# The order of a threshold search among the other work of a tile

**Trace summary.** One profiled execution on the slowest core, in us unless ns is written; L12 is line 12 of the kernel. 1 busy time (PEld: TensorE's weight loads), 2 busy tenths in 40 slices (PEclk: granted clock), 3 DMA queues, 4 the chain that ended last, 5 costly groups with the idle time before them and its releaser, 6 DMA issues.

```text
span 711.3 us, 10668 instructions
## 1 busy us (share of the span) xinstructions
PE 631.7 (89%) x3136; PEld 489.0 (69%) x3136; DVE 519.8 (73%) x1414; ACT 305.9 (43%) x520; POOL 195.3 (27%) x230
## 2 busy tenths in 40 slices
PE   6898999898998998998898977789999999998795
PEld 5686787786787787787787755557676676665462
DVE  5876587576576576577576586778989989898576
ACT  6644524524524534434434424434444444433116
POOL 0522110110111111111111101356455564644405
PEclk9999999999999999999999997899999999999888
DMA  9401001001001000001001022443243332321006
GB/s 356 171 0 31 15 16 30 15 16 30 15 15 29 15 15 29 15 15 29 15 15 30 0 57 88 105 123 90 60 97 81 88 88 59 91 58 31 0 1 236
DMA packets 20335, 40.40 MB, mean 57 GB/s; under 512 B 3952, under 2 KB 4848, under 8 KB 20304
## 3 DMA queue, kind: packets, MB, share of 16 engines
q1 hardware_dynamic: 20304, 40.04, 19.5%
HBM read 23.25 MB, written 4.19 MB: 39 GB/s over the span
## 4 chain that ended last, share of the span: by engine, by line
DVE 42%; issue 23%; PE 18%; ACT 9%; POOL 4%; DVEq 2%; DMA 1%; ACTq 1%; POOLq 0%; SPq 0%
ACT side L1374 5%; DVE spec L1103 4%; DVE search L906 3%; DVE cand L927 3%; PE ps L422 3%; DVE eights L923 3%; PE ps L423 3%; DVE cand L919 3%; PE ps L424 3%; DVE picked L1121 2%; DVE below L914 2%; PE ps L595 2%; ACT s L1344 2%; DVE top L1110 2%; DVE stl L985 2%
## 5 line engine op out<-in xcount | busy, mean ns | idle before, releaser
L1374 ACT ACTIVATE side<-mag,search 128x1376 int8<-128x1376 f32 x64 | 92.3, 1443 | 163.5 <-DVE search L894 122.6
L422 PE MATMUL ps<-wdh,sth 128*128 128x512 f32 (+1 forms) x176 | 76.1, 432 | 0.0
L423 PE MATMUL ps<-wdl,sth 128*128 128x512 f32 (+1 forms) x176 | 73.5, 418 | 0.0
L424 PE MATMUL ps<-wdh,stl 128*128 128x512 f32 (+1 forms) x176 | 73.4, 417 | 0.0
L1561 POOL TENSOR_TENSOR stl<-x_all,sth 128x512 fp32r<-128x512 f32 x15 | 19.9, 1330 | 183.0 <-ACT sth L1339 183.0
L422 PE MATMUL ps<-wgh,sth 128*128 128x512 f32 (+1 forms) x180 | 68.7, 382 | 0.0
L422 PE MATMUL ps<-wuh,xsh 128*128 128x512 f32 (+1 forms) x180 | 68.0, 378 | 0.0
L423 PE MATMUL ps<-wgl,sth 128*128 128x512 f32 (+1 forms) x180 | 67.2, 373 | 0.0
L424 PE MATMUL ps<-wgh,stl 128*128 128x512 f32 (+1 forms) x180 | 66.9, 372 | 0.0
L424 PE MATMUL ps<-wuh,xsl 128*128 128x512 f32 (+1 forms) x180 | 66.7, 371 | 0.0
L423 PE MATMUL ps<-wul,xsh 128*128 128x512 f32 (+1 forms) x180 | 66.5, 370 | 0.0
(11 more groups left out here) (216 smaller groups left out, 1576.0 us busy)
## 6 DMA issues: line engine op xcount, KB each, us to landing
vhat<-vhat SPq DMA_DIRECT2D x32, 256.0 KB, 3.6
x_all<-xT_dram SPq DMA_DIRECT2D x16, 256.0 KB, 2.6
x_all<-x_dram SPq DMA_DIRECT2D x16, 256.0 KB, 2.8
cx<-ctx_in_dram SPq DMA_DIRECT2D x16, 256.0 KB, 2.7
khat<-khat SPq DMA_DIRECT2D x32, 128.0 KB, 2.3
out_dram<-tout SPq DMA_DIRECT2D x16, 256.0 KB, 2.0
x_all<-w_gateT_dram SPq DMA_DIRECT2D x4, 688.0 KB, 6.1
x_all<-w_upT_dram SPq DMA_DIRECT2D x4, 688.0 KB, 6.3
```

Source lines behind the costliest of these rows:

```text
L422: nc.tensor.matmul(out_ap, lhsT=a[0], rhs=b[0], start=start, stop=False)
L423: nc.tensor.matmul(out_ap, lhsT=a[0], rhs=b[1], start=False, stop=False)
L424: return nc.tensor.matmul(out_ap, lhsT=a[1], rhs=b[0], start=False, stop=stop)
L1374: nc.scalar.activation(side[:], mag[:, p], ACT.Sign, bias=thr[:], scale=-1.0, accum_out=balance[:]).then_inc(balanced, 1)
```

**Starting point.**

| what | value |
| --- | --- |
| time, median of 3 runs | 713.87 us (713.15 to 713.88) |
| the profiled execution | 713.13 us, span 711.3 us |
| mean granted TensorE clock | 0.96 |
| TensorE busy with matmuls | 631.7 us (89%) |
| VectorE busy | 519.8 us (73%) |
| ScalarE busy | 305.9 us (43%) |
| GpSimd busy | 195.3 us (27%) |

**Reference program.**

```python
def _L0_attn_ref(x, w_gate, w_up, w_down):        # x is (32, 64, 512), I = 1376
    s = silu(einsum('bsh,ih->bsi', x, w_gate))
    k = int(0.5 * I)
    _, idx = top_k(-abs(s), k)                    # the k smallest magnitudes of each row
    s = s.at[rows, idx].set(0.0)
    s = s * einsum('bsh,ih->bsi', x, w_up)
    return einsum('bsi,hi->bsh', s, w_down)
x = layernorm(x + _L0_attn_ref(x, ...))
x = layernorm(x + autocorrelation(x, ctx, ctx))
x = layernorm(x + ffn(x, ...))
```

**Patch.** VectorE starts the search of tile n directly behind the replacement of tile n-1, and the statistics, the far check and the sparse product of tile n-1 stand between its rounds. The count of the search's last threshold moves from the next iteration to the end of its own. The three subtractions of turned blocks stand behind the last round. ScalarE weighs all four rounds before it copies turned blocks, and in the first iteration the casts of weights and the low halves stand in a new order. The last tile with a next one has an order of its own (`soon`).

```diff
@@ TensorE, iteration1
                 up(1)
-                up(2)
                 if late:
                     count_far()
+                up(2)
@@ VectorE, iteration1
                     dve.wait_ge(balanced, n * len(DAMP) + k + 1)
+                    if k == 0:
+                        wait(dve, far_counted, n)
...
+                def search_count():
+                    dve.wait_ge(moved, (n + 1) * (len(DAMP) + 1))
+                    nc.vector.tensor_scalar(below[:], mag[:, p], thr[:], float(-AIM), ALU.is_le, ALU.add,
+                                            accum_out=miss[:]).then_inc(end_step, 1)
+                    dve.wait_ge(end_step, n * END_STEPS + 1)
+                    nc.vector.tensor_scalar(far[:], miss[:], miss[:], SLACK2, ALU.mult, ALU.is_gt).then_inc(far_known, 1)
...
                     end = Steps(dve, end_step, t, END_STEPS)
-                    dve.wait_ge(moved, (t + 1) * (len(DAMP) + 1))
+                    end.k = 1
                     wait(dve, st_done, t * 3)
-                    end.did(nc.vector.tensor_scalar(below[:], mag_t, thr[:], float(-AIM), ALU.is_le, ALU.add, accum_out=miss[:]))
                     end.settle()
-                    wait(dve, far_counted, t)
-                    nc.vector.tensor_scalar(far[:], miss[:], miss[:], SLACK2, ALU.mult, ALU.is_gt).then_inc(far_known, 1)
...
+                search_end()
+                search_start()
+                if d:
+                    norm1_stats()
+                search_move(0)
+                exact_search()
+                search_move(1)
+                sparsify()
+                search_move(2)
+                soon = isinstance(n, int) and n == NT - 1
+                if soon:
+                    split_sparse(0)
                 times_up(0)
-                if a and not first:
-                    search_move(0)
-                times_up(1)
-                if a and not first:
-                    search_move(1)
-                times_up(2)
-                split_sparse(0)
-                if a:
-                    search_move(2)
-                split_sparse(1)
-                if a:
-                    search_move(3)
+                if not soon:
+                    times_up(1)
+                    times_up(2)
+                search_move(3)
+                if soon:
+                    norm1_apply()
+                    split_sparse(1)
+                    times_up(1)
+                    times_up(2)
+                search_count()
+                if not soon:
+                    split_sparse(0)
+                    split_sparse(1)
                 split_sparse(2)
-                if d and late:
+                if d and not soon:
                     norm1_apply()
@@ ScalarE, iteration1
                     weigh(1)
                     weights(2 * KD + 1)
-                if gate_next and not (isinstance(n, int) and n == 0):
+                    weigh(2)
+                if not a or isinstance(n, int) and n == NT - 1:
+                    copy_st(0)
+                if first:
+                    split_x(1)
+                    weights(2 * KD + 2)
+                if a:
+                    weigh(3)
...
+                elif gate_next:
                     split_x(n + 1)
...
+                    copy_st(0)
+                    copy_st(1)
                     silu(n + 1, 1 - p)
...
+                    copy_st(2)
                     magnitude(n + 1, 1 - p)
@@ GpSimd, iteration1
                 if isinstance(n, int) and n == 0:
+                    pool.wait_ge(piece_lo, 2 * KD)
                     low_piece(2 * KD)
```

More of the change, by code:

```diff
@@ L1017, in norm1_apply @@
                                             ALU.subtract, ALU.mult).then_inc(x1_ready, 1)
-                last = isinstance(n, int) and n == NT
-                if c:
+                if isinstance(n, int) and n == NT:
                     search_end()
-                if last:
                     iteration2(*FIRST2[0])
-                if d:
                     norm1_stats()
-                if c:
                     exact_search()
                     sparsify()
-                late = a and not (isinstance(n, int) and n == NT - 1)
-                if d and not late:
                     norm1_apply()
-                if last:
                     iteration2(*FIRST2[1], beside=split_sparse)
                     return
-                if a:
+                if not a:
+                    norm1_stats()
+                    norm1_apply()
+                    return
+                if isinstance(n, int) and n == 0:
+                    split_late(LATE[1])
                     search_start()
-                first = isinstance(n, int) and n == 0
-                if first:
-                    split_late(LATE[1])
+                    split_late(LATE[2])
                     search_move(0)
-                    split_late(LATE[2])
                     search_move(1)
@@ L1045, in iteration1 @@
                     dve.wait_ge(exact_in, 16 * 2)
-                times_up(0)
-                if a and not first:
-                    search_move(0)
-                times_up(1)
-                if a and not first:
-                    search_move(1)
-                times_up(2)
-                split_sparse(0)
-                if a:
-                    search_move(2)
-                split_sparse(1)
-                if a:
-                    search_move(3)
+                    times_up(0)
+                    times_up(1)
[3 more added lines that the diff above has]
+                    search_count()
+                    return
+                search_end()
+                search_start()
+                if d:
+                    norm1_stats()
+                search_move(0)
+                exact_search()
+                search_move(1)
+                sparsify()
+                search_move(2)
+                soon = isinstance(n, int) and n == NT - 1
+                if soon:
+                    split_sparse(0)
+                times_up(0)
+                if not soon:
+                    times_up(1)
+                    times_up(2)
+                search_move(3)
+                if soon:
+                    norm1_apply()
+                    split_sparse(1)
+                    times_up(1)
+                    times_up(2)
+                search_count()
+                if not soon:
+                    split_sparse(0)
+                    split_sparse(1)
                 split_sparse(2)
-                if d and late:
+                if d and not soon:
                     norm1_apply()
@@ L1387, in iteration1 @@
                     return
+                first = isinstance(n, int) and n == 0
                 if gate_next:
@@ L1394, in iteration1 @@
                     weights(2 * KD + 1)
-                if gate_next and not (isinstance(n, int) and n == 0):
-                    split_x(n + 1)
[L1397 to L1407, removed]
-                    silu(n + 1, 1 - p)
[L1409 to L1417, removed]
-                    magnitude(n + 1, 1 - p)
-                    weights(*range(2 * KD + 4, PIECES))
+                    weigh(2)
[6 more added lines that the diff above has]
+                    weigh(3)
+                if first:
+                    weights(2 * KD + 3)
+                    silu(1, 1)
+                    weights(2 * KD + 4)
+                    magnitude(1, 1)
+                    weights(2 * KD + 5)
+                elif gate_next:
+                    split_x(n + 1)
+                    copy_st(0)
+                    copy_st(1)
+                    silu(n + 1, 1 - p)
+                    copy_st(2)
+                    magnitude(n + 1, 1 - p)
+                else:
+                    copy_st(1)
+                    copy_st(2)
+                    if a:
+                        act.wait_ge(dft_in, 16)
+                        nc.scalar.copy(dfts[0][:], dft_raw[:]).then_inc(dft_hi, 1)
+                        split_x1(0, 0)
             def split_x1(m, p):
```

**Estimate beforehand.** The search chain through VectorE and ScalarE was taken to bound the kernel. At 25.3 to 26.1 us a tile against 26.8, it saves 10 to 20 us over 14 or so tiles; 9 taken gave 705 us, between 695 and 717.

**Outcome.** Change in run time: -4.2%.

The changed kernel takes 683.45 us (median of 4 runs, 682.66 to 684.28) against 713.51 us for the kernel before, run beside it: a ratio of 0.958, with a 95% interval of 0.9563 to 0.9596. That is 30 us faster, far outside the predicted range. The profiled execution has a span of 682.3 us against 711.3 us, and a mean granted TensorE clock of 0.971 against 0.96.

A forecast was written before the change was run, and what follows sets the result against it.

The forecast's parts named there:

- What bounds the kernel: In steady tiles the VectorE-ScalarE search chain sets the pace, 27.6 us between replacements; TensorE waits for a turned block's last subtraction.
- The mechanism: Statistics, far check and sparse product, 4.4 us, move into the rounds' waits; part returns ahead of the first subtraction.
- The sum of the new chain: Per full-clock tile: 14 to 14.7 us to the first subtraction's end, about 6 us for two blocks, 5.3 us for the replacement.
- The discount for the clock: Of 10 to 20 us saved, 9 taken: in tiles at clock 0.94, matmuls between the blocks lie bare on the chain.
- The ceiling of 1.7 us a tile: TensorE is busy 25.2 to 25.3 us of each 27 us window, so only about 1.7 us is open to reordering.
- The way to the other side: TensorE's wait at the second turned block grows, clock falls in most tiles: about 27.5 us each, 722 us; slower has chance 0.22.

**Why the prediction was wrong.**

The main cause is the early start of the search. The kernel before ran the statistics of the layer norm, the far check and the sparse product of tile n-1, 4.4 us together on VectorE, ahead of the search of tile n, and then had VectorE idle while ScalarE weighed the threshold. The change puts that work into those waits, and a steady tile takes 24.66 us instead of 26.70 us. With the early start kept and the turned blocks put between the rounds again the kernel took 678.8 us, against 683.5 us with the whole change and 713.5 us before. With the early start undone and the blocks left in a group it took 764.1 us, part of it from a lower clock. The two parts don't simply add up: copying the blocks in a group costs 5 us behind the early start (683.5 against 678.8 us) and 50 us without it (764.1 against 714.2 us).

- **What bounds the kernel: right.** The prediction named the search chain through VectorE and ScalarE, with TensorE waiting for the subtraction of a turned block. TensorE's idle time in front of the turned blocks, as ended by those subtractions, fell from 35.9 to 12.5 us. Once the chain is shorter, TensorE's own work of 24.4 us a tile is nearly as long as it.
- **The mechanism: right in direction.** The 4.4 us go into the rounds' waits, and as much is given back ahead of the first subtraction, because all rounds, the products and the count now come there; in return they no longer stand behind it. The first subtraction ended 13.86 us behind the replacement instead of 13.40 us, and what follows it to the end of the next replacement took 10.8 us instead of 14.2 us (13.0 us in the tile before it, at full clock).
- **The sum of the new chain: too long, and the larger part of the miss.** Forecast were 14 to 14.7 us to the end of the first subtraction, about 6 us for the two other blocks, and 5.3 us for the replacement, 25.3 to 26.1 us in all (the terms add up to 26.0). Measured were 13.86, 5.49 and 5.34 us, 24.7 us. A threshold move takes 1.32 us instead of 0.23 us, as feared, yet the first term is still below its lower figure. The 6 us were set against 8.7 us from a tile at the lower clock; in the tile before it, at full clock, that stretch was already 7.5 us. The excess is 0.6 to 1.4 us a tile, 8 to 20 us over 14 tiles, and 14 us at the middle of the sum.
- **The discount for the clock: wrong in its mechanism.** The sum gave 10 to 20 us, and the prediction kept only 9 of them because some tiles ran TensorE at a lower clock and the matmuls between the blocks would lie bare on the chain: some 6 us off the middle of the sum. The matmuls do lie on the chain, but it treated the low clock as given. In the kernel before, the clock fell behind four of TensorE's waits, of 1.90 to 2.19 us. The change cuts the wait to 0.23 to 0.31 us, and all steady tiles run at 1.00. Filling most of the wait in the kernel before with matmuls whose result is not used, and changing nothing else, brought 708.4 us against 714.2 us, a gain of 2 to 7 us by its interval. So the clock added to the gain, where the prediction had it take from it.
- **The ceiling of 1.7 us a tile: wrong.** It was the most that any reordering could save, taken from TensorE's busy time of 25.2 to 25.3 us in two windows of 27 us. But the tile at full clock took 26.44 us, so its window holds more than one tile, and in the other window the matmuls at the lower clock counted as work. With the early start kept and the blocks between rounds a tile takes 24.43 us and TensorE is busy for nearly all of it, so 26.70 - 24.43 = 2.3 us a tile were open. The measured 2.04 us lie above the ceiling.
- **The way to the other side** (a longer wait at the second turned block, with the clock falling in most tiles) is real, though not in this kernel. With the early start undone and the grouped blocks kept, TensorE waited 3.39 to 4.78 us there, the clock fell to 0.50 behind such a wait, and a tile took 30.8 us on average.
- **The two other parts that were undone** bring nothing. With rounds put back between the blocks the kernel took 678.8 us, 4.7 us less than with the change whole, and with the order of casts put back it took 682.1 us, with an interval that overlaps the changed kernel's (ratios of 0.9533 to 0.9565 and 0.9563 to 0.9596).

The Trainium skill's page "TensorE: Matmul & The Clock Gate" (Part 1: The HAM clock gate) says that the reduced clock is the default state and that activity releases it, with two levels, 1.2 and 2.4 GHz. The windows agree: 1.00 while TensorE is fed, 0.50 to 0.52 behind the waits it fell after, and 1.00 again once matmuls have run. With the wait filled, the steady tiles of the kernel before all ran at 1.00: here the lower clock hung on the wait, though not every wait as long was followed by it.

**What to carry to other kernels.**

When a chain passes back and forth between two engines, look for what the first one does between the end of one chain and the start of the next: work that moves into its waits can leave the chain (here 4.4 us of each tile did), while work put in front of an operation that another engine waits for comes onto the chain again, and the two have to be set against each other. A TensorE wait that the change removes can take the slow clock behind it away too, so price the new order at full clock first and treat the slow clock as the rival only where the new wait is longer than the old. For a ceiling, take the engine's work from a stretch where it runs without waits, at full clock and over a whole number of tiles; busy time of windows with waits and slow matmuls in them overstates it.

**What the runs showed of the hardware.**

From the second to the 15th replacement of the kernel before, TensorE's wait ahead of the second group of turned blocks lay between 1.15 and 2.21 us. The four tiles at the lower clock had waits of 2.19, 1.92, 1.90 and 1.90 us, and those with 1.69 us or less kept 1.00. But three others with 1.90, 2.01 and 2.21 us kept it too. This is the wait of 2.01 us, behind which the clock stayed at 1.00, and the shorter one of the next tile, behind which it fell to 0.50:

```profile
351.64 0.63 PE L595 MATMUL ps<-ident,cand 128*128 128x128 f32 x4 [2.01 <-DVE stl L985]
...
377.99 0.81 PE L595 MATMUL ps<-ident,cand 128*128 128x128 f32 x4 [1.90 <-DVE stl L985]
```

So the length of the wait alone doesn't tell which tile falls, and what does is not shown. In the windows of another such tile above, the clock stood at 0.62 and 0.52 from 272 to 276 us.

A VectorE operation on one column can take as long as a GpSimd operation that started with it. These are lines of the changed kernel's timeline:

```profile
250.53 0.22 DVE L908 SCALAR_TENSOR_TENSOR search<-search 128x1 f32<-128x1 f32 x1
...
252.99 1.30 POOL L1585 TENSOR_TENSOR xsl<-x_all,xsh 128x512 fp32r<-128x512 f32 x1 [6.95 <-ACT xsh L1350]
252.99 1.31 DVE L908 SCALAR_TENSOR_TENSOR search<-search 128x1 f32<-128x1 f32 x1
```

The threshold move takes 0.22 us alone and 1.31 us beside the subtraction on GpSimd, and ends with it. The Trainium skill's page "SBUF — State Buffer" (Who interferes with whom) says that a VectorE instruction with two inputs in SBUF contends with a GpSimd instruction that reads SBUF, and calls the shared ports an exclusive lock. The trace agrees, though no run took the GpSimd operation away.
